# A graph network and graph attention over 16 graphs: another sequence of the last units, and other engine orders at both ends

**Profile.** How to read it: one execution, slowest core, us unless ns; L and a number is a source line. 1 busy time by engine, 2 the same in 40 slices (tenths; PEclk the granted TensorE clock), 3 DMA queues, 4 the chain that set the end, 5 groups by cost and what they waited for, 6 DMA issues and landing times.

```text
span 430.5 us, 6585 instructions
## 1 busy us (share of the span) xinstructions
PE 400.2 (93%) x1778; PEld 302.1 (70%) x1778; DVE 383.3 (89%) x855; ACT 358.2 (83%) x711; POOL 224.5 (52%) x250
## 2 busy tenths in 40 slices
PE   2999999999999999999999999999999999899372
PEld 1677777777878687787878687787878777675242
DVE  1668999999999999999999999999999989989854
ACT  2556689798989899898989899898989759888885
POOL 1315172619375572919375572919375462644454
PEclk9999999999999999999999999999999999999687
DMA  8453313516052341616052241616053204020002
GB/s 254 165 233 113 158 30 124 215 49 246 25 198 97 100 179 40 244 51 244 26 206 88 104 168 47 245 50 245 26 200 117 93 19 160 1 97 2 25 1 97
DMA packets 15011, 51.47 MB, mean 120 GB/s; under 512 B 1792, under 2 KB 2304, under 8 KB 11008
## 3 DMA queue, kind: packets, MB, share of 16 engines
q1 hardware_dynamic: 14400, 50.34, 33.5%
q10 hardware_dynamic: 576, 0.73, 0.5%
HBM read 46.86 MB, written 4.19 MB: 119 GB/s over the span
## 4 chain that ended last, share of the span: by engine, by line
PE 85%; DVE 6%; ACT 3%; issue 3%; DMA 1%; POOL 1%; DVEq 0%; ACTq 0%; POOLq 0%
PE p_agg L551 19%; PE p_gat L648 11%; PE p_r L503 5%; PE p_z L503 5%; PE p_z L505 5%; PE p_z L504 5%; PE p_r L504 5%; PE p_r L505 5%; PE p_nat L610 5%; PE p_gat L674 3%; PE p_in L503 2%; PE p_in L504 2%; PE p_in L505 2%; PE p_hn L503 2%; PE p_hn L505 2%
## 5 line engine op out<-in xcount | busy, mean ns | idle before, releaser
L551 PE MATMUL p_agg<-edge,nat_lo 128*128 128x512 f32 x188 | 75.5, 402 | 1.0 <-DVE edge L1332 1.0
L551 PE MATMUL p_agg<-edge,nat_hi 128*128 128x512 f32 x188 | 73.7, 392 | 0.0
L399 POOL TENSOR_TENSOR x_div<-x,inv_sum 128x512 f32<-128x512 f32 x15 | 15.6, 1041 | 108.3 <-DVE inv_sum L1432 108.3
L424 POOL TENSOR_TENSOR hT_lo<-hT,hT_hi 128x512 fp32r<-128x512 f32 x32 | 42.9, 1341 | 39.9 <-ACT hT_hi L939 39.9
L648 PE MATMUL p_gat<-prob,x_div 128*128 128x512 f32 x120 | 55.5, 606 | 1.5 <-POOL x_div L399 1.5
L1426 DVE CUSTOM_DVE_ANT_0 prob<-prob,off 128x512 f32<-128x512 f32 x64 | 52.6, 830 | 0.1
L978 ACT ACTIVATE prob<-prob,neg_max 128x512 f32<-128x512 f32 x64 | 46.0, 724 | 1.5 <-DVE neg_max L1426 1.5
L935 ACT ACTIVATE p_in<-p_in,cols 128x512 f32<-128x512 f32 x48 | 31.9, 665 | 13.7 <-DVE p_in L1350 13.5
L389 POOL TENSOR_TENSOR prod<-y,wa_mid 128x1024 f32<-128x1024 f32 x15 | 35.9, 2393 | 13.9 <-DVE y L1383 13.9
L551 PEld LDWEIGHTS p_agg<-edge,nat_lo 128*128 128x128 f32 x188 | 35.3, 188 | 9.8 <-issue 2.3
L648 PEld LDWEIGHTS p_gat<-prob,x_div 128*128 128x128 f32 x120 | 23.2, 195 | 25.6 <-issue 22.4
(11 more groups left out here) (136 smaller groups left out, 1130.7 us busy)
## 6 DMA issues: line engine op xcount, KB each, us to landing
adjT_in<-in_adjT SPq DMA_DIRECT2D x16, 1024.0 KB, 5.5
adj_in<-in_adj SPq DMA_DIRECT2D x15, 1024.0 KB, 4.8
x_nat<-in_x SPq DMA_DIRECT2D x16, 256.0 KB, 2.6
hT<-in_xT SPq DMA_DIRECT2D x16, 256.0 KB, 2.6
x_res<-in_x SPq DMA_DIRECT2D x16, 256.0 KB, 5.1
out<-out_nat SPq DMA_DIRECT2D x15, 256.0 KB, 4.1
adj_in<-in_adj SPq DMA_DIRECT2D x4, 256.0 KB, 6.9
w_all<-in_weights ACTq DMA_DIRECT2D x1, 384.0 KB, 6.4
```

The costliest lines, as they stand in the source:

```text
L424: nc.gpsimd.tensor_tensor(hT_lo[g % RING][:, :], hT[g % RING][(k + 1) % 2][:, :], hT_hi[g % RING][:, :].bitcast(f32), ALU.subtract).then_i ...
L551: last = nc.tensor.matmul(p_agg[:, :], part[g % RING][:, s * D:(s + 1) * D], edge[g % RING][:, s, :], start=(s == 0 and part is nat_lo), s ...
```

**Starting point.**

| what | value |
| --- | --- |
| median of 3 runs | 432.93 us (432.57 to 433.97) |
| profiled execution, its time and its span | 432.42 us, 430.5 us |
| TensorE busy (PE) | 400.2 us, 93% |
| VectorE busy (DVE) | 383.3 us, 89% |
| ScalarE busy (ACT) | 358.2 us, 83% |
| GpSimd busy (POOL) | 224.5 us, 52% |
| mean granted clock of TensorE | 0.983 |
| chain that ended last, by engine | PE 85%, DVE 6%, ACT 3%, issue 3%, others 3% |

**Reference program.**

```python
def _L0_gnn_ref(x, adj, weight, w_ih, w_hh, b_ih, b_hh):
    A = (adj != 0).astype(x.dtype)
    h = x
    for i in range(3):
        m = jnp.einsum('bnd,de->bne', h, weight[i])
        aggr = jnp.einsum('bst,bsd->btd', A, m)
        h = _gru_cell(aggr, h, w_ih, w_hh, b_ih, b_hh)   # gates r, z, n
    return h

def _L1_gnn_ref(x, adj, W, a):
    h = jnp.einsum('bnf,fo->bno', x, W)
    s1, s2 = h @ a[:128, 0], h @ a[128:, 0]
    e = leaky_relu(s1[:, :, None] + s2[:, None, :], 0.2)
    att = softmax(where(adj > 0, e, -9e15), axis=1)
    return elu(jnp.einsum('bij,bjo->bio', att, h))

x = layernorm(x + _L0_gnn_ref(x, adj, ...))     # x: 16 x 512 x 128
x = layernorm(x + _L1_gnn_ref(x, adj, W, a))    # adj: 16 x 512 x 512
```

**Modification.** UNITS gets another sequence after (12, 0), its last twelve units being written out, and TURNS, the order of the state transposes, another after (10, 0). The lists of all engines are reordered at the start (graphs 0 to 3) and at the end (graphs 9 to 15), and the loops between them end two or three rounds earlier. Three waits are added in the VectorE functions make_t1, add_x and make_off. On ScalarE's queue the weights W0 and WIH are issued ahead of WHH; on SyncE's queue the first adjacency tile goes ahead of x. The instructions themselves keep their number, shape and type.

```diff
-    UNITS += [(t - k, k) for t in range(3, B - 1) for k in (2, 1, 0)]
-    UNITS += [(B - 3, 2), (B - 1, 0), (B - 2, 1), (B - 1, 1), (B - 2, 2), (B - 1, 2)]
+    UNITS += [(t - k, k) for t in range(3, 13) for k in (2, 1, 0)]
+    UNITS += [(13, 0), (12, 1), (11, 2), (12, 2), (13, 1), (14, 0), (13, 2), (14, 1), (15, 0), (14, 2), (15, 1), (15, 2)]
...
             # sync
+            load_first_adj(0)
             load_x(0)
-            load_first_adj(0)
+            load_xT(0)
             load_first_adj(1)
             load_first_adj(2)
-            load_xT(0)
             load_first_adj(3)
...
             # tensor, start
             fold_weights(0)
             fold_weights(1)
             aggregate_first(0)
-            fold_weights(2)
             aggregate_first(1)
             aggregate_first(2)
             aggregate_first(3)
+            hidden_z(0, 0)
             hidden_r(0, 0)
             hidden_n(0, 0)
             message_r(0, 0)
             message_n(0, 0)
-            hidden_z(0, 0)
+            fold_weights(2)
             hidden_n(1, 0)
...
             # tensor, end
             aggregate(15, 1)
             hidden_n(15, 1)
             hidden_r(15, 1)
             hidden_z(15, 1)
+            message_r(15, 1)
             message_n(15, 1)
+            attend(12)
             message_z(15, 1)
-            turn_h(14, 1)
-            message_r(15, 1)
-            attend(12)
-            hidden_n(14, 2)
+            turn_h3(14)
             times_w(12)
-            aggregate(14, 2)
             turn_h(15, 1)
             spread_s1(13)
-            hidden_r(14, 2)
-            hidden_z(14, 2)
-            message_r(14, 2)
-            message_n(14, 2)
-            message_z(14, 2)
             aggregate(15, 2)
             hidden_n(15, 2)
+            hidden_z(15, 2)
             hidden_r(15, 2)
             message_r(15, 2)
-            hidden_z(15, 2)
+            message_z(15, 2)
             message_n(15, 2)
-            turn_h3(14)
-            message_z(15, 2)
             attend(13)
             turn_h3(15)
             times_w(13)
...
             attend_half(0)
+            attend_half(1)
             times_w_half(0)
-            attend_half(1)
             times_w_half(1)
...
             # scalar
+            act.dma_start(w_all[:, W0:WHH], weights[:, W0:WHH]).then_inc(w_in, 16)
             act.dma_start(w_all[:, WHH:GWT], weights[:, WHH:GWT]).then_inc(whh_in, 16)
-            act.dma_start(w_all[:, W0:WHH], weights[:, W0:WHH]).then_inc(w_in, 16)
...
             # vector, functions
             def make_t1(g, k):
...
+                if PLACE[g, k] >= 1:
+                    dve.wait_ge(t2_made, PLACE[g, k])
...
             def add_x(b):
                 dve.wait_ge(h3_turned, b + 1)
+                if b >= 2:
+                    dve.wait_ge(x1_made, b - 1)
...
             def make_off(b):
...
+                if b >= 2:
+                    dve.wait_ge(masked, NT * (b - 1))
...
             # vector, end
             make_e(15, 2)
             make_h(15, 2)
-            sum_dots(14)
+            moments(14, 0)
             add_x(15)
+            node_stats(15, 0)
+            moments(15, 0)
             scale_dots(14)
-            node_stats(15, 0)
             make_elu(13)
             sum_last_dots()
-            moments(15, 0)
             mask_tile(14, 0)
             mask_tile(14, 1)
+            scale_dots(15)
             mask_tile(14, 2)
             mask_tile(14, 3)
```

More of the change, by code:

```diff
@@ L321, in _ @@
                 load_x_res(b + 1)
+            load_adjT(9)
+            store(6)
+            load_x(12)
+            load_xT(13)
+            load_adj(13)
+            load_adjT(10)
+            store(7)
+            load_x(13)
+            load_adj(14)
+            load_x(14)
+            load_adjT(11)
+            load_x(15)
+            load_xT(14)
+            load_x_res(10)
+            load_xT(15)
+            load_adj(15)
+            load_x_res(11)
+            store(8)
+            load_x_res(12)
+            load_x_res(13)
             load_adjT(12)
+            load_adjT(13)
             store(9)
[L324 to L326 removed]
             load_adjT(14)
@@ L461, in _ @@
                 divide_x1(b + 1)
+            low_xT(12)
+            root(7, 1)
+            low_h(10, 1)
+            low_x(12)
+            low_h(11, 0)
+            add_elu(8)
+            low_xT(13)
+            low_x(13)
+            root(9, 0)
+            products(9)
+            low_x(14)
+            low_h(11, 1)
+            low_h(12, 0)
+            products(10)
+            divide_x1(9)
+            low_h(13, 0)
+            low_h(12, 1)
+            root(10, 0)
+            low_x(15)
+            add_elu(9)
+            root(8, 1)
             low_xT(14)
-            root(9, 1)
-            low_h(12, 1)
             products(11)
             root(11, 0)
-            add_elu(10)
-            low_h(13, 0)
-            low_x(14)
-            low_h(13, 1)
-            root(10, 1)
[L472 to L483, removed]
+            divide_x1(10)
+            low_h(13, 1)
+            low_xT(15)
+            low_h(14, 0)
+            root(9, 1)
+            products(12)
+            divide_x1(11)
+            root(12, 0)
+            add_elu(10)
+            low_h(14, 1)
+            products(13)
+            root(13, 0)
+            low_h(15, 0)
+            add_elu(11)
+            divide_x1(12)
+            root(10, 1)
+            products(14)
             low_h(15, 1)
+            divide_x1(13)
             root(11, 1)
             add_elu(12)
-            divide_x1(13)
-            products(14)
             root(14, 0)
@@ L792, in _ @@
                 turn_h(t, 0)
+            message_r(9, 2)
+            hidden_z(9, 2)
+            message_n(9, 2)
+            spread_s1(8)
+            message_z(9, 2)
+            aggregate(10, 1)
+            hidden_n(10, 1)
+            hidden_r(10, 1)
+            hidden_z(10, 1)
+            message_r(10, 1)
+            message_n(10, 1)
+            message_z(10, 1)
+            aggregate(11, 0)
+            hidden_r(11, 0)
+            hidden_n(11, 0)
+            hidden_z(11, 0)
+            message_r(11, 0)
@@ new lines, in _ @@
+            message_n(11, 0)
+            turn_h(10, 1)
+            message_z(11, 0)
+            attend(8)
+            aggregate(10, 2)
+            hidden_z(10, 2)
+            turn_h(11, 0)
+            hidden_r(10, 2)
+            times_w(8)
+            hidden_n(10, 2)
+            message_r(10, 2)
+            message_z(10, 2)
+            message_n(10, 2)
+            hidden_n(11, 1)
+            aggregate(11, 1)
+            hidden_z(11, 1)
+            turn_h3(9)
+            hidden_r(11, 1)
@@ new lines, in _ @@
+            message_z(11, 1)
+            message_r(11, 1)
+            message_n(11, 1)
+            aggregate(12, 0)
+            hidden_z(12, 0)
+            hidden_r(12, 0)
+            hidden_n(12, 0)
+            message_r(12, 0)
+            message_n(12, 0)
+            message_z(12, 0)
+            aggregate(13, 0)
+            hidden_r(13, 0)
+            hidden_n(13, 0)
+            turn_h(11, 1)
+            message_r(13, 0)
+            hidden_z(13, 0)
+            spread_s1(9)
+            message_z(13, 0)
@@ new lines, in _ @@
+            turn_h(12, 0)
+            message_n(13, 0)
+            hidden_r(12, 1)
+            aggregate(12, 1)
+            hidden_z(12, 1)
+            hidden_n(12, 1)
+            turn_h3(10)
+            message_n(12, 1)
+            message_r(12, 1)
+            aggregate(11, 2)
+            message_z(12, 1)
+            hidden_n(11, 2)
+            hidden_r(11, 2)
+            hidden_z(11, 2)
+            turn_h(13, 0)
+            message_r(11, 2)
+            message_n(11, 2)
+            attend(9)
@@ L1187, in _ @@
                 gate_n(t, 0)
-            high_xT(15)
-            normalize_out(9)
+            high_xT(13)
+            normalize_out(7)
+            agg_part(10, 2)
+            keep_yT(8)
+            high_h(11, 0)
+            high_nat(11, 0)
+            gate_hn(10, 2)
+            gate_r(10, 2)
+            elu_min(8)
+            gate_z(10, 2)
+            elu_exponent(8)
+            gate_n(10, 2)
+            gate_hn(11, 1)
+            high_x(13)
+            agg_part(11, 1)
+            gate_z(11, 1)
@@ new lines, in _ @@
+            gate_r(11, 1)
+            agg_part(12, 0)
+            gate_n(11, 1)
+            high_x(14)
+            gate_r(12, 0)
+            gate_hn(12, 0)
+            normalize_x1(9)
+            agg_part(13, 0)
+            gate_n(12, 0)
+            gate_z(12, 0)
+            high_h(11, 1)
+            high_nat(11, 1)
+            gate_hn(13, 0)
+            high_h(12, 0)
+            gate_r(13, 0)
+            high_nat(12, 0)
+            leaky(9, 0)
+            leaky(9, 1)
+            leaky(9, 2)
@@ new lines, in _ @@
+            gate_z(13, 0)
+            gate_n(13, 0)
+            agg_part(12, 1)
```

(141 more changed lines are left out.)

458 lines of the change are left out of this document (226 added, 232 removed).

**Predicted.** TensorE was taken as the limit on nearly the whole span, its matmuls unchanged, so only waits move the time: 1.1 + 0.6 + 1.8 + 0.8 = 4.3 us, 432.9 - 4.3 = 428.6 us, range 424.5 to 432.4.

**Effect.** The edit cost 1.1% of the run time.

The changed kernel takes 437.78 us (437.00 to 438.16) beside 432.84 us for the kernel before: ratio 1.0110 [1.0088, 1.0131], slower by 1.1%. Measured once more, beside other runs of the kernel before, it was 436.92 beside 433.11 us, 1.0084 [1.0068, 1.0101]. The profiled spans are 436.3 us (mean granted clock 0.975) and 430.5 us (0.983), 5.8 us apart where the medians are 4.9, for executions of one kernel differ: in a set of 13 the kernel before had spans of 431.5 to 432.4 us in ten at a mean clock of 0.980, and of 430.6 to 431.0 us in three at 0.983.

What follows compares the result with a forecast made beforehand.

Steps and rivals of the forecast that it cites:

- The start: First matmul's wait for its weight block, now queued ahead of a larger one: half the possible saving, 1.1 us gained.
- The sequence of the last units: Attention products of graphs 10 to 12 between late units fill TensorE's idle time, 340 to 380 us: net gain 0.6 us.
- The strongest way to the other side: Uncovered chain (15, 1) to (15, 2) costs some 4 us, tail gives nothing: about 435 us; slower had chance 0.12.
- The turn of the last graph: Tail: graph 14's addition, statistics and moments leave the chain ahead of the last turn, gaining 1.8 us.
- The two halves of the last attention: Tail: second half's last attention product no longer waits for first half's yT copy and weight product, gaining 0.8 us.

**Why the prediction was wrong.**

**The main cause.** The changed kernel is 0.84 to 1.10% slower (3.8 and 4.9 us in two measurements), and two reorderings are shown to cost time, as each now makes an engine hold back a value that the next step needs. The first is the new lists of the start: put alone into the kernel before they cost 0.39% [0.23, 0.54], 1.6 us, and with them alone put back the changed kernel came down to 1.0032 [1.0016, 1.0049]. The second is the new orders behind the last unit: from the first attention product of the last graph to the end every trace with them takes 14.5 us, and every trace with the old ones 12.9 to 13.0. With these alone put back the ratio was 1.0047 [1.0032, 1.0062] instead of 1.0084 and 1.0110. Beside the same runs of the kernel before, though, a near copy of the changed kernel (only the small bias operations moved) took just 0.4 us more than that, so these orders are worth 0.1 to 0.6% of the whole time.

What the new sequence of the last units costs is open. The ratios leave 0.08% for it (1.0047 against 1.0039), less than their intervals of 0.15% to either side can tell. Single traces say more: from the high half of (11, 0), a unit that stands in the same place in both sequences, to the first attention product of the last graph, seven traces with the new sequence took 155.1 to 156.8 us, and that of the kernel before 153.9. But the other trace with the old sequence, that of the new start alone, took 155.7 us, 1.6 of them made by a lower clock.

**The start** was forecast to gain 1.1 us, half of what a weight transfer queued first could save. The transfer did what was expected and more: the first matmul came 1.5 us earlier. What failed is the step from there to the end: that a head start on TensorE is kept. The second graph's first unit didn't come earlier (its aggregate's high half at 23.29 us, before 23.32): TensorE's matmuls mostly started 0.43 us or more apart until 15.4 us, before until 13.0, and its aggregate then waited 1.0 us in both traces for VectorE's adjacency tile, begun at 19.67 us, before at 19.75. From it to the first graph's second unit the changed kernel then took 7.13 instead of 5.82 us, and the lag of 1.3 us stood unchanged up to 264 us. What the reordered lists of that stretch hold up was put at nothing. The second layer of graph 0 needs the turned state of its first, and in the new lists this branch stands behind the message of graph 1 on three engines: VectorE makes the low half of graph 1's aggregate ahead of graph 0's new state and graph 1's first gate product ahead of the turned state's low half, TensorE has graph 1's message ahead of graph 0's turn, and ScalarE has the r gate of graph 1 ahead of the turned state's copy. That copy came at 26.87 us instead of 24.45. With all lists of the start put back the distance was 5.82 us again. With two VectorE calls back (graph 1's low half and its adjacency tile) it stayed at 7.13, and with TensorE's turn and that low half back at 7.06. In that last trace the copy stands behind the r gate on ScalarE until 25.66 us, and its low half behind the gate product on VectorE until 26.43. That these places together are the cause, and no other call of the start, is read from the traces and not shown by a run: the last two weren't moved alone.

**The sequence of the last units** was forecast to gain 0.6 us, since attention products would fill TensorE's idle time between 340 and 380 us. They did: it fell from 3.17 to 0.38 us. But 2.04 us of idle time appeared between 380 and 390 us, and the last unit's high half lost 2.9 us more against the kernel before (lag 1.38 us at 264, 4.26 us there). From the high half of (11, 0) to the last one TensorE's idle time was 3.17 us before and 3.19 us after. The step that failed is reading idle time in a window as time to be won: the end hangs on the state of the last graph, which passes through ScalarE's list too. There two norms of 1.64 us each stand ahead of the n gate of the last graph's second layer, and graph 13's exponentials ahead of the last high half. How much each of these is worth stays open: moving one norm brought the last high half forward by 0.45 us only, and then blocked a load behind a store. Of the 2.9 us part is a matter of the point chosen, as the turn of graph 14 now comes ahead of it.

**The strongest way to the other side** had named the uncovered chain between the last two units, at some 4 us, and its time of 435 us was nearer than the forecast. The stretch was indeed long, 16.57 us, and in it TensorE waited 1.11 and 0.71 us for the state of the second last unit, so an uncovered chain was there, at some 1.8 us. But with another unit put back between the two the stretch was longer, 24.6 us, and the kernel slower still (440.16 us, 1.0152): there the scores of graph 13 held up the last aggregate, waiting 2.36 us for graph 12's attention. So the 4 us of that chain aren't shown to be the reason, and that the sum came near is in part luck: neither the lists of the start nor those of the last stretch, which cost the time shown, were in it.

**The turn of the last graph** was forecast to gain 1.8 us, as graph 14's addition, statistics and moments (0.68 + 0.77 + 0.37 us) leave the chain ahead of it. From the last high half to the last turn the time went from 8.79 to 8.30 us, and to 7.59 in a second trace of the changed kernel at a higher clock: 0.5 to 1.2 us. The term was mis-sized; work that leaves a chain is worth its full length only if nothing else is due there nearly as late. What took its place isn't shown.

**The two halves of the last attention** were forecast to gain 0.8 us, one product no longer waiting for the other's copy. On that piece the gain was larger: from the start of the first half's product to the end of the second half's weight product 4.90 instead of 6.09 us, 1.2 us. What failed is that all else in the new order was put at nothing. Graph 13's second moments were moved behind graph 14's elu, its root behind graph 14's sum, and its output norm behind the last exponentials. The addition of the last graph's first half, whose elu was ready at 427.24 us, waited for that norm until 429.20. From the first product to the end it was 14.54 instead of 12.90 us, and with the old orders behind the last unit 12.94.

**What to carry to other kernels.**

When several in-order lists are rewritten at once, follow one value that the next layer needs through every list, and price what now stands ahead of it on each engine; undoing one list alone cures nothing if another holds the same value back. A head start at the first instruction is worth nothing until it reaches a point that the later work waits for, so compare the two kernels at such points, unit by unit, rather than by idle time. Work moved "to later" in the last microseconds must have somewhere to hide: here a norm of 1.6 us, until then hidden, held up the last additions.

**What the runs showed that was not expected.**

Tiny VectorE operations become long beside GpSimd. VectorE after, bias operations of two columns:

```profile
15.18 1.18 DVE L1699 TENSOR_TENSOR both_b<-cols 128x2 f32<-128x2 f32 x1
16.28 0.14 DVE L1700 TENSOR_SCALAR half_b<-cols 128x1 f32<-128x1 f32 x1
16.39 1.22 DVE L1702 TENSOR_SCALAR half_b<-both_b 128x2 f32<-128x2 f32 x1
```

GpSimd after, in the same stretch:

```profile
15.05 1.29 POOL L437 TENSOR_TENSOR hT_lo<-hT,hT_hi 128x512 fp32r<-128x512 f32 x1 [4.49 <-ACT hT_hi L1017]
16.29 1.29 POOL L431 TENSOR_TENSOR nat_lo<-x_nat,nat_hi 128x512 fp32r<-128x512 f32 x1
```

VectorE before, with GpSimd idle:

```profile
16.09 0.15 DVE L1508 TENSOR_TENSOR both_b<-cols 128x2 f32<-128x2 f32 x1
...
16.27 0.17 DVE L1511 TENSOR_SCALAR half_b<-both_b 128x2 f32<-128x2 f32 x1
```

Two of the three end with the GpSimd operation beside them (16.36 and 17.61 us, GpSimd 16.34 and 17.58). The Trainium skill's page "SBUF — State Buffer", section "SBUF: two separate sides", says that VectorE and GpSimd share a pair of ports as an exclusive lock, held for a whole instruction, against which a VectorE operation runs if it has two inputs in SBUF (beside a GpSimd operation that reads there) or works in a two-port mode. The trace agrees with it for the first, which adds two inputs in SBUF: 1.18 us where 0.15 was enough. The third, with one input, took 1.22 us where 0.17 was enough; whether it ran in a two-port mode no run here shows. The one on a single column took 0.14 us beside GpSimd.

The same wait can end at either clock level. With the new start alone TensorE waited 1.93 us for a low half, until 373.87 us; the kernel before waited 1.92 us for the same, until 373.19. What followed, before and with the new start alone (granted clock third from the end):

```profile
373.19:376.00 2.81, 2.81 (x14) 2.36 (x15) 2.81 (x5) 2.35 (x5) 1.92 (x2) 1.00 0.00 0
373.87:376.89 3.02, 3.02 (x10) 2.40 (x11) 3.02 (x5) 2.33 (x5) 2.14 (x2) 0.57 0.00 0
```

In this execution the clock granted there was 0.57, so mostly the lower of the two levels (1.2 GHz); in the kernel before it was 1.00 (2.4 GHz) from 373.19 to 376.00 us. The lag against the kernel before grew from 0.66 to 2.24 us, so a single profile can mislead by that much. And one queue passes a delay on: with graph 10's norm made 15 us later on ScalarE (398.08 instead of 382.98 us), its store held the load behind it, and VectorE waited 5.84 us for that load.
